# A four-network graph kernel on one core: product order in two stages, a second norm run two turns behind, and bias rows added by TensorE in three stages

## What was changed

1. C1 and S1: all tile products of the next quad stand between the turn and the first weights, and the four carry products (now a function `carries` of their own) between the first and second weights.
2. LB: VectorE and ScalarE run a software pipeline. In turn n they do the first norm's sums of quad n, `lnw`, `lnb`, `x` and the second norm's sums of quad n-1, and the second norm's coefficients and scaling of quad n-2, with buffers and semaphores of their own (`stat2`, `mv2`, `sd2`, `rs2`, `nb2`, `vd2`, `vd3`, `ad2`) and `U` and `OWN` in turn for the normed rows. TensorE's turn and WX product lag two quads. The four S matrices of a quad are one instruction.
3. LA and LB: the bias is put in rows 32 to 34 of `eb2` in three bf16 parts, and one bf16 product with `ones_bias` opens each bank of sums. VectorE's bias addition `comb` goes; the norm reads the sums from PSUM.
4. TensorE's loop peels turns 1 and 2 off in every stage.

```diff
-                    pe.wait_ge(vd.sem, vd.at(s, n, "comb") - 2 * len(vd.order[kind]))
+                    if kind in ("LA", "LB"):
+                        pe.wait_ge(ad.sem, ad.at(s, n, "n") - 2 * len(ad.order[kind]))
+                        mm(PS[:, 2 * h, :], ones_bias[:, :], eb2[:, s - 5, :, :].rearrange("p j c -> p (j c)"),
+                           True, False)
+                    else:
+                        pe.wait_ge(vd.sem, vd.at(s, n, "comb") - 2 * len(vd.order[kind]))
...
                 if kind == "C1":
                     t3()
                     pe.wait_ge(vd.sem, vd.at(s, n, "comb"))
                     turn4(PS[:, 4], U).then_inc(pd.sem, 1)
                     t2()
+                    t1()
+                    t0()
                     pe.wait_ge(ad.sem, ad.at(s, n, "uT"))
                     mm(PS[:, 5, :], w1[:, 0:P], UT[:, :]).then_inc(pd.sem, 1)
                     mm(PS[:, 6, :], w1[:, P:2 * P], UT[:, :]).then_inc(pd.sem, 1)
-                    t1()
+                    carry4()
                     pe.wait_ge(ad.sem, ad.at(s, n, "h1a"))
                     pe.wait_ge(vd.sem, vd.at(s, n, "h1b"))
                     for j in range(4):
                         for k in (0, 1):
                             i = mm(bank(7)[:, j, :], H1T[:, k, P * j:P * j + P], w2[:, k, :], k == 0, k == 1)
-                        if j == 1:
-                            t0()
                     i.then_inc(pd.sem, 1)
...
                     turn4(PS[:, 4], U).then_inc(pd.sem, 1)
                     t2()
+                    t1()
+                    t0()
                     pe.wait_ge(ad.sem, ad.at(s, n, "uT"))
                     mm(PS[:, 6, :], w1l[:, :], UT[:, :], True, False)
                     mm(PS[:, 6, :], w1r[:, :], OT[:, :], False, True).then_inc(pd.sem, 1)
-                    t1()
+                    carry4()
                     pe.wait_ge(ad.sem, ad.at(s, n, "hT"))
                     rows4(bank(7), H1T[:, 0, :], w2l[:, :]).then_inc(pd.sem, 1)
-                    t0()
                     rows4(bank(4), H1T[:, 0, :], w2r[:, :]).then_inc(pd.sem, 1)
...
+                    def next_carries():
+                        if at < LAST:
+                            carries(s, n + 1, 1 - h)
+                            if kind == "LB" and at >= behind:
+                                tail_turn(s, n - behind)
+                            if kind == "LB" and at < LAST - 1:
+                                edge_terms(s, n + 2)
+                            if at >= behind:
+                                tail_rows(s, n - behind)
...
-                elif kind in ("LA", "LB"):
-                    if kind == "LA":
-                        dve.wait_ge(ad.sem, ad.last(s, n, "n"))
+                elif kind == "LA":
                     aggregated(s, n)
-                    step(s, n, v.tensor_tensor(U4, A, on4(bias_r[:, s - 5, :]), ALU.add), "comb", s3)
-                    sums(s, n, U, "", (s2,), (s1,))
+                    sums(s, n, A, "", (s3, s2), (s1,))
                     coef(s, n, "", (s0,))
...
+            def finish_lb(s, n, h, ahead):
+
+                s3, s2, s1, s0 = ahead
+                x_, sums_ = LBU[1 - h], bank(2 * h)
...
+                if now:
+                    aggregated(s, n)
+                    for j in range(4):
+                        i = v.bn_stats(stat[:, j, :], sums_[:, j, :])
+                    i.then_inc(vd.sem, 1)
+                if later:
+                    dve.wait_ge(ad2.sem, ad2.at(s, n - 2, "sd"))
+                    v.reciprocal(rs2[:, :], sd2[:, :]).then_inc(vd3.sem, 1)
+                if late:
+                    dve.wait_ge(ad.sem, ad.at(s, n - 1, "n"))
+                    lnw = step2(s, n - 1, v.tensor_tensor(x_, x_, on4(lnw_r[:, :]), ALU.mult), "lnw")
+                if later:
+                    alone(dve, (vd3.sem, vd3.at(s, n - 2, "rs")))
+                    v.scalar_tensor_tensor(nb2[:, :], mv2[:, :, 0], -1.0, rs2[:, :], ALU.mult,
+                                           ALU.mult).then_inc(vd3.sem, 1)
+                if now:
+                    alone(dve, (vd.sem, vd.at(s, n, "stats")))
+                    for j in range(4):
+                        i = v.bn_aggr(mv[:, j, :], stat[:, j, :])
+                    i.then_inc(vd.sem, 1)
+                s3()
+                if late:
+                    lnw()
+                    lnb = step2(s, n - 1, v.tensor_tensor(x_, x_, on4(lnb_r[:, :]), ALU.add), "lnb")
+                if now:
+                    dve.wait_ge(ad.sem, ad.at(s, n, "sd"))
+                    v.reciprocal(rs[:, :], sd[:, :]).then_inc(vd.sem, 1)
+                s2()
+                if now:
+                    alone(dve, (vd.sem, vd.at(s, n, "rs")))
+                    v.scalar_tensor_tensor(nb[:, :], mv[:, :, 0], -1.0, rs[:, :], ALU.mult, ALU.mult).then_inc(vd.sem, 1)
+                if late:
+                    dve.wait_ge(xin.sem, xin.at(s, n - 1, "rows"))
+                    dve.wait_ge(st_x.sem, st_x.at(s, n - 1))
+                    dve.wait_ge(ad2.sem, ad2.last(s, n - 1, "g"))
+                    lnb()
+                    x_made = step2(s, n - 1, v.scalar_tensor_tensor(RB[:, :, :], x_, 0.0, XIN[:, :, :],
+                                                                    ALU.max, ALU.add), "x")
+                if not isinstance(n, int) or n < LAST - 1:
+                    messages(s, n + 2, h)
+                if late:
+                    x_made()
+                    for j in range(4):
+                        i = v.bn_stats(stat2[:, j, :], RB[:, j, :])
+                    step2(s, n - 1, i, "stats")()
+                    for j in range(4):
+                        i = v.bn_aggr(mv2[:, j, :], stat2[:, j, :])
+                    i.then_inc(vd2.sem, 1)
...
                 elif kind == "LB":
-                    ahead(3)
+                    at = n if isinstance(n, int) else 2
+                    if at < LAST:
+                        carried(s, n + 1, 1 - h, 3)
                     sqrts(s, n)
-                    scaled(s, n, ACT.Identity, "", U, U)
-                    ahead(2, 1, 0)
-                    sqrts(s, n, "2")
-                    scaled(s, n, ACT.Relu, "2")
+                    if at > 1:
+                        scaled2(s, n - 2)
+                    if at < LAST - 1:
+                        edge_relu(s, n + 2)
+                    if at > 1:
+                        tail_turned(s, n - 2)
+                    scaled(s, n, ACT.Identity, bank(2 * h), LBU[h])
+                    if at < LAST:
+                        carried(s, n + 1, 1 - h, 0)
+                    if at:
+                        sqrts2(s, n - 1)
+                    if at > 1:
+                        tail_out(s, n - 2)
```

More of the change, by code:

```diff
@@ L44 @@
 FIRSTS = CARRY_ROW[3] + 1
+BIAS = 32
 ONE_BANK = ('C1', 'C2', 'S1', 'S2', 'LA', 'LB')
@@ L124, in gnn_program @@
         eps = sb("eps", [P, 1])
-        ones_row = sb("ones_row", [P, P], bf16)
+        ones_row, ones_bias = (sb(n, [P, P], bf16) for n in ("ones_row", "ones_bias"))
         w1 = sb("w1", [P, 256])
@@ L141, in gnn_program @@
             sb(n, [P, D]) for n in ("b2_r", "b2l_r", "lnw_r", "lnb_r", "gout_r", "c2_r"))
-        bias_r = sb("bias_r", [P, 3, D])
+        bias_r = sb("bias_r", [P, D])
         rel, deg, wgcn, winv, wl2, dis2, te1, te2, te3, te4 = (
@@ L196, in gnn_program @@
         den = sb("den", [P, 4, 2])
+        stat2 = sb("stat2", [P, 4, 6])
+        mv2 = sb("mv2", [P, 4, 2])
+        sd2, rs2, nb2 = (sb(n, [P, 4]) for n in ("sd2", "rs2", "nb2"))
         ea_in = sb("ea_in", [P, 4, ED])
@@ L232, in gnn_program @@
         w_high, w_mid = (lend(2 * ROOM + 7200 + k * 192, 3, 64).bitcast(bf16) for k in (0, 1))
-        b_in, b_rest, b_sum = (lend(2 * ROOM + 7600 + k * 384, 3, D)[0:3] for k in range(3))
-        b_high, b_mid = (lend(2 * ROOM + 8800 + k * 192, 3, 64)[0:3].bitcast(bf16) for k in (0, 1))
+        b_in, b_rest, b_sum = (lend(2 * ROOM + 7600 + k * 384, 3, D) for k in range(3))
+        b_high, b_mid = (lend(2 * ROOM + 8800 + k * 192, 3, 64).bitcast(bf16) for k in (0, 1))
         is_part = lend(2 * ROOM + 9200, 3)
@@ L238, in gnn_program @@
         e_rest = lend(2 * ROOM + 9300 + 512, 2, 4 * ED)
+        LBU = (U[:, :, :], OWN[:, :, 0:D])
         PS = ctx.enter_context(nc.psum_tensor("PS", [P, 8, 512], f32))
@@ L320, in gnn_program @@
             "S2": ("comb", "x", "stats", "aggr", "rs", "nb"),
-            "LA": ("comb", "stats", "aggr", "rs", "nb"),
-            "LB": ("comb", "stats", "aggr", "rs", "nb", "lnw", "lnb", "x", "stats2", "aggr2", "rs2", "nb2"),
+            "LA": ("stats", "aggr", "rs", "nb"),
+            "LB": ("stats", "aggr", "rs", "nb"),
             "GA": ("den", "comb", "dene", "rden", "norm"),
@@ L330, in gnn_program @@
             "S1": ("oT", "uT", "hT", "rA"), "S2": ("sd", "g"),
[1 row of a table removed]
+            "LA": ("sd", "n"), "LB": ("sd", "n"),
             "GA": ("uT", "rows", "nv")})
```

(165 more changed lines are left out.)

7 lines of the change are left out of this document (4 added, 3 removed), and 1 row of the table ad.

## The computation

```python
edge_index = jnp.stack([src, dst])
h = relu(layernorm(x)); x = x + gcn(h)      # 2 layers, hidden 256, stages C1 C2
h = relu(layernorm(x)); x = x + sage(h)     # 2 layers,              stages S1 S2
h = relu(layernorm(x)); x = x + edgeconv(h, edge_attr_16)  # 3 layers, LA LA LB
h = relu(layernorm(x)); x = x + gat(h)      # 4 layers, 2 heads,     GA GA GA GZ

# one layer of edgeconv (L = 3)
hx = h @ lin_w[l]
ea = relu(edge_attr @ edge_w1[l] + edge_b1[l]) @ edge_w2[l] + edge_b2[l]
msg = hx[row] * w[:, None] + ea
out = segment_sum(msg, col, num_segments=n) + bias[l]
mu = out.mean(-1, keepdims=True); var = ((out - mu) ** 2).mean(-1, keepdims=True)
h = relu((out - mu) * rsqrt(var + LN_EPS) * ln_w[l] + ln_b[l])
```

## Where the time went without the edit

| what | value |
|---|---|
| time, median of 3 runs | 6671.95 us (6667.89 to 6674.51) |
| profiled execution: time, span | 6683.69 us, 6681.9 us |
| busy PE / DVE / ACT / POOL | 66% / 57% / 44% / 52% |
| mean granted clock | 0.848 |
| stage C1, from first to last H1T of the stage | 1773.6 to 2157.6 us |
| stage S1 | 2521.0 to 2942.4 us |
| stages LA, LA, LB | 3265.4 to about 4440 us |

### Its profile

How to read it: one execution, slowest core, us unless ns; L and a number is a source line. 1 busy time by engine, 2 the same in 40 slices (tenths; PEclk the granted TensorE clock), 3 DMA queues, 4 the chain that set the end, 5 groups by cost and what they waited for, 6 DMA issues and landing times. The chain is left out here.

```text
span 6681.9 us, 125449 instructions
## 1 busy us (share of the span) xinstructions
PE 4418.0 (66%) x28875; PEld 3717.4 (56%) x28950; DVE 3833.9 (57%) x13851; ACT 2944.6 (44%) x7261; POOL 3487.0 (52%) x4337
## 2 busy tenths in 40 slices
PE   4888888888788668877798966630660480282065
PEld 3666666666566666667787856630550370272065
DVE  5777777777544883347677767730650460261186
ACT  3777777777432333335576755530230130031043
POOL 3444444444470747327575665027457556556666
PEclk9999999999999659998999987765895795696576
DMA  3555555555442665448543444222232232232143
GB/s 98 184 187 187 187 187 186 186 186 186 128 115 70 198 181 136 115 122 218 151 118 96 113 113 116 82 69 53 73 95 53 61 103 58 51 102 70 43 115 91
DMA packets 1002707, 815.71 MB, mean 122 GB/s; under 512 B 103820, under 2 KB 836818, under 8 KB 1002616
## 3 DMA queue, kind: packets, MB, share of 16 engines
q1 hardware_dynamic: 908536, 650.27, 31.5%
q0 software_dynamic: 94080, 164.48, 10.3%
HBM read 359.28 MB, written 459.01 MB: 122 GB/s over the span
## 5 line engine op out<-in xcount | busy, mean ns | idle before, releaser
L839 POOL DMA_INDIRECT G<-table,idx_all x1568 | 1522.7, 971 | 1308.3 <-issue 670.6
L1411 PE MATMUL PS<-G,S 128*128 (+2 forms) x4312 | 852.3, 304 | 6.4 <-DMA G<-table,idx_all 2.4
L1411 PEld LDWEIGHTS PS<-G,S 128*128 128x128 f32 x4312 | 731.4, 220 | 55.8 <-issue 48.2
L839 POOL DMA_INDIRECT G<-table,idx_l x588 | 581.6, 989 | 336.2 <-issue 178.7
L1734 ACT ACTIVATE CR<-PS 65x128 f32<-65x128 f32 (+3 forms) x1078 | 289.1, 268 | 1021.2 <-PE PS L1411 1009.6
L1411 PE MATMUL PS<-CR,LO 97*128 97x128 f32 (+1 forms) x4312 | 655.3, 301 | 64.4 <-ACT CR L1734 64.4
L1408 PE MATMUL PS<-ident,ES 128*98 128x128 f32 x16 | 4.2, 420 | 1002.3 <-DVE ES L470 1002.3
L1411 PE MATMUL PS<-G,FS 128*65 (+2 forms) x3234 | 521.2, 301 | 216.9 <-DVE den L1343 100.7
L1411 PEld LDWEIGHTS PS<-CR,LO 97*128 97x128 f32 x4312 | 606.9, 217 | 75.7 <-ACT CR L1734 75.7
L792 POOL DMA_INDIRECT XIN<-in_x,idx_x x196 | 187.5, 957 | 846.0 <-ACT GN L1734 732.4
L470 DVE COPY ES<-G 128x392 f32<-128x392 f32 x4 | 2.1, 528 | 1016.5 <-DMA G<-table,idx_all 1016.5
(11 more groups left out here) (287 smaller groups left out, 11282.1 us busy)
## 6 DMA issues: line engine op xcount, KB each, us to landing
table<-G SPq DMA_DIRECT2D x392, 260.0 KB, 2.5
table<-G SPq DMA_DIRECT2D x392, 256.0 KB, 2.1
table<-RO SPq DMA_DIRECT2D x245, 256.0 KB
table<-RO SPq DMA_DIRECT2D x196, 260.0 KB
OWN<-table SPq DMA_DIRECT2D x196, 260.0 KB
XIN<-xrows SPq DMA_DIRECT2D x196, 256.0 KB
OWN<-table SPq DMA_DIRECT2D x147, 256.0 KB
xrows<-RB SPq DMA_DIRECT2D x147, 256.0 KB
```

Of the source, the lines that this page charges most:

```text
L839: g.indirect_dma_start(G[:, t, 0:w], None, TAB[s], bass.IndirectOffsetOnAxis(ap=idx[:, t:t + 1], axis=0)).then_inc(gat[t % 4].sem, 16)
L1411: return nc.tensor.matmul(o, l, r, start=start, stop=stop)
```

## Measured

Run time went down by 3.1%.

The kernel after takes 6468.13 us, median of 4 runs (6458.16 to 6469.58), beside 6670.3 us of the kernel before on the same chip: ratio 0.9693, 95% interval 0.9676 to 0.971. That is 202 us less, forecast were 167 us less, and 6468 lies within 6450 to 6570.

What follows compares the result with a forecast made beforehand. Stages run one after another, C1, S1 and LA bound by TensorE, LB by a chain through VectorE and ScalarE: 6672 - 52 (C1) - 50 (S1) - 85 (LB) + 20 (LA) = 6505 us, between 6450 and 6570.

Steps and rivals of the forecast that it cites:

- all three of its terms: Stage terms of the forecast: C1 and S1 gain 52 and 50 us, LB gains 85 us, LA loses 20 us.
- TensorE waits only for the copies, and the moved products cover them: C1 and S1: copies back to SBUF cost 1.09 and 1.02 us a quad; nearly all goes, 52 and 50 us.
- a loop of engines sets the turn, and a new one will set it after: LB: a VectorE and ScalarE chain takes 11.57 us a quad; the new loop near 9.8 us, gain 85 us.
- the new loop: LB: 4.9 us from sums to messages, 2.6 us messages and second sums, 2.3 us next turn's start; near 9.8 us.
- the clock: LB: a slower clock takes some of the 88 us gain, leaving 85 us.
- taking the bias addition and three selection instructions off VectorE helps: LB: the bias addition goes, counted within the 85 us gain without a size of its own; selection instructions not mentioned.
- the bias product costs TensorE its full length: LA: TensorE busy 76.96 of 80 us; the new product adds 0.25 us over 98 quads, 24 us, net +20 us.
- what shorter waits give back: LA: waits that shorten return 4 us of the bias product's 24 us.
- Nothing changes elsewhere: Setup and plain stage, C2, S2, GA and GZ to the end: forecast difference 0 us.
- an LB turn of 15 us: LB: engines tied across three quads wait in turn, about 15 us a quad, +170 us, kernel 6760 us; chance of slower 0.03.

## Looking back

### Why the prediction was right, and where a step was wrong

The main cause of the measured 202 us has two parts of about equal size. TensorE no longer waits for copies in C1 and S1 (55.7 and 55.0 us), and LB's turn no longer holds the second norm of its own quad (104.7 us). Each was shown alone: the new product order alone made C1 351.5 and S1 386.9 us, as in the joined change, and took 102 us from the kernel (ratio 0.9843); with the lag in LB undone and everything else kept, LB took 575.1 us instead of 468.3, and the kernel had the ratio 0.9851 instead of 0.9693.

The forecast of 6505 us was 37 us too high. It was too careful in all three of its terms: by 9 us in C1 and S1, by 20 us in LB and by 27 us in LA. Setup, which it put at nothing, took some of that back.

**C1 and S1: TensorE waits only for the copies, and the moved products cover them.** Right. The forecast took PE's waits in a stretch of each stage (1.09 and 1.02 us a quad), times 49: 102 us. It became 111 us. Each wait was at most 0.6 us. Two tile products more now cover the one ahead of the first weights, and the four carry products (1.06 us in the trace after) the one ahead of the second, so all of it went. Where the other 9 us came from is not shown.

**LB: a loop of engines sets the turn, and a new one will set it after.** Right in kind, 20 us too small. The loop in the trace of the kernel before: the second norm's scaling on ScalarE, after it the edge relu, the edge terms on TensorE, VectorE's messages and residual, the root, and the second scaling of the next quad, 11.57 us later.

```profile
4244.03 1.65 ACT L1734 ACTIVATE GN<-RB,nb,rs 128x128 f32<-128x128 f32 x4 [0.52 <-DVE nb L1263]
...
4246.29 0.68 ACT L1734 ACTIVATE H1T<-PS,eb 128x512 f32<-128x512 f32 x1
...
4247.10 0.61 PE L1411 MATMUL PS<-eb,ones_row 128*128 128x512 bf16 x1 [4.20 <-ACT H1T L1734]
...
4249.69 1.12 DVE L1240 SCALAR_TENSOR_TENSOR G<-G,wl,PS 128x128 f32 x4 [1.61 <-PE PS L1411]
...
4252.60 0.69 DVE L1368 SCALAR_TENSOR_TENSOR RB<-U,XIN 128x512 f32<-128x512 f32 x1 [0.39 <-DVE U L1364]
...
4254.79 0.30 ACT L1734 ACTIVATE sd<-mv,eps 128x4 f32<-128x4 f32 x1 [2.86 <-DVE mv L1255]
...
4255.60 1.65 ACT L1734 ACTIVATE GN<-RB,nb,rs 128x128 f32<-128x128 f32 x4 [0.52 <-DVE nb L1263]
```

The loop after, as forecast: sums, root, second scaling, edge relu, edge terms, messages, second sums.

```profile
4051.59 0.37 DVE L1433 BATCH_NORM_AGGREGATE mv<-stat 128x2 f32<-128x6 f32 x4
...
4052.00 0.30 ACT L1852 ACTIVATE sd<-mv,eps 128x4 f32<-128x4 f32 x1 [1.19 <-DVE mv L1433]
4052.20 1.63 ACT L1852 ACTIVATE GN<-RB,nb,rs 128x128 f32<-128x128 f32 x4
...
4053.74 0.67 ACT L1852 ACTIVATE H1T<-PS,eb 128x512 f32<-128x512 f32 x1
...
4054.63 0.63 PE L1507 MATMUL PS<-eb,ones_row 128*128 128x512 bf16 x1
...
4057.28 1.12 DVE L1286 SCALAR_TENSOR_TENSOR G<-G,wl,PS 128x128 f32 x4 [2.49 <-PE PS L1507]
...
4061.12 0.37 DVE L1433 BATCH_NORM_AGGREGATE mv<-stat 128x2 f32<-128x6 f32 x4
```

The forecast said 4.9 us from the sums to the messages and 9.8 us in all. The rows give 5.7 us (4057.28 - 4051.59) and 9.53 us. The stage's mean over 49 quads fell from 11.7 to 9.6 us, 2.1 and not 1.8 us a quad. The mis-sized terms are the new loop, put at 9.8 us, and the clock, for which the forecast took 3 us off the gain. The first leg is longer where the edge terms run at the lower clock: their products take 1.92 us in this turn and 1.05 us in the next one at full clock, whose messages begin 4.5 us after the sums. The mean clock in LB rose from 0.80 to 0.87, so the clock gave and did not take. That this loop sets the turn was tested by breaking it: with the edge relu and the edge terms put ahead of the second scaling and its turn, LB took 381.9 us instead of 468.3. In that kernel the relu starts right behind its product:

```profile
4001.52 0.38 PE L1507 MATMUL PS<-eat,ew 128*128 128x512 bf16 x1
...
4001.93 0.69 ACT L1852 ACTIVATE H1T<-PS,eb 128x512 f32<-128x512 f32 x1 [0.17 <-PE PS L1507]
```

In the kernel after the same pair is 4.1 us apart, with the roots and the second scaling of other quads between them on ScalarE:

```profile
4059.21 0.38 PE L1507 MATMUL PS<-eat,ew 128*128 128x512 bf16 x1
...
4063.27 0.67 ACT L1852 ACTIVATE H1T<-PS,eb 128x512 f32<-128x512 f32 x1
```

The Trainium skill, page "PSUM — Partial Sum Buffer", section "Engine vs sequencer instructions", states that the queues of ScalarE, VectorE and GpSimdE are strict FIFO. By that rule ready work waits behind work that isn't, and the two pairs agree: 4.1 us against 0.4 us by place in the queue alone.

**LB: taking the bias addition and three selection instructions off VectorE helps.** Wrong as a gain of its own. With the lag undone and this work still saved, LB took 575.1 us, beside 572.5 us with the LB of before. VectorE's wait for its messages grew from 1.4 to 1.7 us a quad (52.6 and 65.3 us in 440 us of LB each) and its wait for the roots from 0.6 to 0.9 us (21.6 and 34.7 us), together as much as the 0.7 us of work that it was spared. A step taken off an engine that waits later in the same loop becomes wait. What this work brings once the lag is there was not measured.

**LA: the bias product costs TensorE its full length, since it is 96% busy.** Wrong, and the largest miss: forecast +20 us, measured -7.3 us. Two terms were mis-sized. The product was put at 24 us; without it (and with no bias) the two stages took 598.3 us in all, with it 598.2 and 599.4 us in two kernels on the same chip, so it costs at most 1 us. It stands between TensorE's turn and its products with `OT`, where TensorE waited for ScalarE's copy, up to 0.3 us a quad (8.5 us in 33 waits when the product was left out), and its 0.2 us fit into that. TensorE's 77 of 80 us busy was read as "bound by TensorE's work". The missing 3 us were short waits, one a quad, every other one with no releaser shown ("issue"); in 160 us of LA before (3330:3490) they are

```profile
PE PS L1411 <- ACT OT L1734: 3.0, 14, 0.2
PE PS L1411 <- issue: 2.4, 14, 0.2
```

LA's turn was 5.83 us before and after, and 5.83 us with the product left out: ScalarE's three copies (1.6 us) and the 4.2 us of TensorE's products that follow them, and the new product runs beside the copies. The other term is what shorter waits give back, put at 4 us. The stages took 606.9 us with VectorE's bias addition and 599.4 us with the changes to LA, on one chip 7.5 us less. That is not a shorter turn either: from 606.4 to 599.1 us, 4.3 us are the last three turns of the two stages, in which the products for later quads run out (14.0 and 14.3 us before, 11.7 and 12.4 after), and 2.6 us the time to the first copy to `RO`. Which part of the change shortened them was not separated.

**Nothing changes elsewhere.** Nearly. Setup is longer: the second bias is cut into bf16 parts in a second pass of eight steps on VectorE, 5.6 us, and the first hidden relu of the plain stage starts at 87.5 instead of 81.6 us. On one chip the work ahead of C1 took 1762.7 us without the LA and LB parts and 1769.1 to 1772.0 us with them, so 6 to 9 of the 14.4 us are the change's; the rest is not explained.

**The other side, an LB turn of 15 us.** It did not come; the engines tied together across three quads waited less than before: TensorE's longest kind of wait in LB was 162.4 us in 440 us before (for the edge relu) and 61.1 us in 320 us after (for the scaled rows).

### What to carry to other kernels

Follow the loop that returns to the same instruction one turn later, across engines, and write down its sum before and after the change; work taken off the loop's waiting side gave nothing here, and moving the edge relu and its products ahead of an older quad's second norm gave 86 us on top of the software pipeline, nearly as much as the pipeline itself. When an engine is 96% busy, look at what its last 4% wait for before pricing new work on it: if it is one wait a turn, work placed ahead of that wait can be free up to its length, as the 0.2 us product in LA was. And compare turns, not only stage times: LA's turn stayed at 5.83 us while the stages got 7 us shorter at their ends. Waits per quad times quads was a good price for the reordering (102 forecast, 111 measured) where the products put into each wait were longer than it.

### What the runs showed of the hardware beyond what was expected

TensorE's granted clock followed the loop: 0.80 over LB before (3900:4340), 0.87 after (3850:4170), and 1.00 with the edge work first, with TensorE busy 63%, 77% and 84% of the stretch (3850:4090 for the last). Part of what a shortened wait gives back is the clock of the work inside the loop: four edge products took 1.92 us at the lower level (1.2 GHz) in one turn and 1.05 us at the upper (2.4 GHz) in the next. The windows over these products in the kernel after (columns as above) have the clock at 0.50 in the first and 1.00 in the second:

```profile
4055.00:4056.90 1.90, 1.90 (x10) 1.84 (x9) 0.00 (x0) 1.88 (x6) 0.00 (x0) 0.50 0.37 112
4064.30:4065.30 1.00, 1.00 (x10) 1.00 (x9) 0.01 (x1) 1.00 (x3) 0.00 (x0) 1.00 0.00 0
```

In both turns TensorE had waited for the scaled rows before its turn of `GN`, 1.95 us ahead of the slow one and 1.57 us ahead of the fast one:

```profile
4053.97 0.87 PE L1504 MATMUL PS<-ident,GN 128*128 128x128 f32 x4 [1.95 <-ACT GN L1852]
...
4063.50 0.65 PE L1504 MATMUL PS<-ident,GN 128*128 128x128 f32 x4 [1.57 <-ACT GN L1852]
```

Executions of one kernel differ by 10 us: of the four of the kernel after, the profiled one took 6458 us and the others 6468 to 6470. It waited 14 to 17 us less for the rows that a DMA brings to GA than each of the five other profiles (327.8 us against 342.0 to 345.0). That the DMA is the cause is not shown, since none of the three others was profiled.
